# A layer of attention and a quantised FFN: other orders in the first stage, other staging buffers, and V stored as low half, high half, ones

**Trace summary.** How to read it: one execution, slowest core, us unless ns; L and a number is a source line. 1 busy time by engine, 2 the same in 40 slices (tenths; PEclk the granted TensorE clock), 3 DMA queues, 4 the chain that set the end, 5 groups by cost and what they waited for, 6 DMA issues and landing times.

```text
span 1317.9 us, 28743 instructions
## 1 busy us (share of the span) xinstructions
PE 1272.1 (97%) x10727; PEld 699.9 (53%) x10727; DVE 995.6 (76%) x2299; ACT 758.9 (58%) x1307; POOL 838.9 (64%) x570
## 2 busy tenths in 40 slices
PE   7799999999999999999889999999999999999998
PEld 3354444444444445656546556566555665655543
DVE  7665678889896577888768888888888888888221
ACT  5556013122231157888758878878878787877600
POOL 2223233333333247899869999999999999999700
PEclk9899999999999999999989999999999999999999
DMA  8441735546643136586953333343495464332241
GB/s 313 150 81 52 178 113 154 166 122 201 187 137 116 48 73 77 72 137 92 90 128 131 98 114 98 105 151 124 118 188 131 111 173 114 108 96 69 67 144 56
DMA packets 173434, 160.88 MB, mean 122 GB/s; under 512 B 75376, under 2 KB 132976, under 8 KB 173296
## 3 DMA queue, kind: packets, MB, share of 16 engines
q1 hardware_dynamic: 156976, 143.31, 43.2%
q10 hardware_dynamic: 16320, 15.73, 3.8%
HBM read 95.68 MB, written 55.71 MB: 115 GB/s over the span
## 4 chain that ended last, share of the span: by engine, by line
PE 83%; DVE 5%; SPq 4%; ACT 2%; DMA 2%; issue 2%; POOL 2%; POOLq 0%; DVEq 0%; ACTq 0%
PE bank L234 9%; PE bank L235 8%; PE bank L1215 8%; PE bank L236 8%; PE bank L1216 8%; PE bank L1217 8%; PE bank L838 8%; PE bank L1587 7%; PE bank L1615 5%; PE bank L1616 4%; DVE arena L858 2%; PE bank L632 2%; PE bank L633 2%; SPq L1273 2%; PE bank L634 2%
## 5 line engine op out<-in xcount | busy, mean ns | idle before, releaser
L1366 POOL TENSOR_TENSOR arena<-arena 128x768 f16<-128x768 f32 x384 | 627.2, 1662 | 80.7 <-DVE arena L1511 67.3
L855 DVE CUSTOM_DVE_ANT_0 bank<-bank,arena 128x128 f32<-128x128 f32 (+3 forms) x512 | 242.2, 500 | 90.0 <-PE bank L838 89.7
L1441 ACT ACTIVATE arena<-bank 128x512 f32<-128x512 f32 x448 | 262.9, 588 | 81.7 <-PE bank L1587 81.3
L234 PE MATMUL bank<-wslot,xnT_h 128*128 128x512 f16 x640 | 243.7, 381 | 14.0 <-DVE arena L1537 9.8
L1448 ACT ACTIVATE arena<-arena 128x768 f16<-128x768 f32 (+1 forms) x320 | 248.4, 776 | 6.1
L235 PE MATMUL bank<-wslot,xnT_h 128*128 128x512 f16 x640 | 242.6, 379 | 0.0
L236 PE MATMUL bank<-wslot,xnT_l 128*128 128x512 f16 x640 | 242.6, 379 | 0.0
L838 PE MATMUL bank<-arena 96*128 96x512 f16 (+3 forms) x768 | 221.5, 327 | 4.7 <-DVE arena L858 4.7
L1587 PE MATMUL bank<-arena 98*128 98x128 f16 (+3 forms) x1152 | 221.1, 273 | 2.6 <-DMA arena<-arena 2.1
L1019 POOL TENSOR_TENSOR arena<-arena 128x512 f32<-128x512 f32 x32 | 50.5, 1578 | 235.0 <-DVE arena L1085 234.9
L1215 PE MATMUL bank<-xnT_h,arena 128*128 128x512 f16 x512 | 194.6, 380 | 0.0
(11 more groups left out here) (123 smaller groups left out, 1695.2 us busy)
## 6 DMA issues: line engine op xcount, KB each, us to landing
arena<-in_L_attn_x SPq DMA_DIRECT2D x34, 256.0 KB, 3.0
arena<-v_scr SPq DMA_DIRECT2D x64, 130.0 KB, 2.6
q_scr<-arena ACTq DMA_DIRECT2D x64, 128.0 KB
w_scr<-arena SPq DMA_DIRECT2D x32, 256.0 KB, 3.2
arena<-q_scr SPq DMA_DIRECT2D x64, 128.0 KB, 2.6
arena<-k_scr SPq DMA_DIRECT2D x64, 128.0 KB, 2.5
wslot<-w_scr SPq DMA_DIRECT2D x16, 512.0 KB, 4.6
y_scr<-arena SPq DMA_DIRECT2D x32, 256.0 KB, 2.1
```

What stands on the lines that cost most here:

```text
L234: pe.matmul(acc[:], xnT_h[:, c, at], w_h, start=(c == 0), stop=False)
L1366: nc.gpsimd.tensor_tensor(p_l[:, n % 2, cs], p32[:, cs], p_h[:, n % 2, cs], ALU.subtract).then_inc(s_lop, 1)
L1441: act.activation(p32[:, 512 * u:512 * u + 512], src, ACT.Exp, scale=scales[n % H // HG]).then_inc(s_exp, 1)
```

**Old kernel.**

- median of three runs: 1323.01 us (1317.3 to 1323.4)
- profiled execution: 1319.66 us, its span 1317.9 us
- busy, share of the span: TensorE 97%, VectorE 76%, GpSimd 64%, ScalarE 58%
- busy share from 1000 to 1250 us: TensorE 99%, GpSimd 92%, ScalarE 78%, VectorE 78%
- matmuls of the probabilities with V: 2304 of the high half (L1615), 2304 of the low half (L1616), 65 columns each
- from one start to the next, 512 columns: 0.215 us (0.43 us from 48.3 to 51.7 us, from 127.9 to about 130.4 us, and from 665.3 to 669.3 us)
- from one start to the next, 128 columns: 0.056 us (16 transposes in 0.89 us)

**Computes.**

```python
xn = _layernorm(x, axis=-1)                      # x: (2, 1024, 1024), f32
x = x + attn(xn, wq, wk, wv, wo) + ffn(xn, W_q, scale, zero)

# attn: 32 heads of 32, causal
q = rotary((xn @ wq).reshape(b, s, H, HD)); k = rotary((xn @ wk).reshape(b, s, H, HD))
v = (xn @ wv).reshape(b, s, H, HD)
scores = einsum('bqhd,bkhd->bhqk', q, k) / sqrt(HD)
probs = softmax(where(causal, scores, min))
out = einsum('bhqk,bkhd->bqhd', probs, v).reshape(b, s, d) @ wo

# ffn: 4-bit weights in groups of 64
w = ((unpack(W_q).reshape(-1, 64) - zero[:, None]) * scale[:, None]).reshape(1024, 1024)
ffn = einsum('bsi,oi->bso', xn, w)
```

**Change tried.** V is laid out as low half, high half, ones, in the stage of batch 0 and in the staging buffers of batch 1, so that the product of the low half of the probabilities takes the last 33 columns (high half, ones) and leaves out low by low; the product of the high half still takes 65. In the first stage the orders of ScalarE and VectorE are rearranged around tiles 2 to 6 and 12 to 15, and TensorE's transposes follow a table of places. The FFN and output pieces take as staging buffers the places of the second and third buffer of V, no longer those of the first and second. Two waits of ScalarE at head 2 are left out, and the maxima on VectorE are regrouped between its other steps.

```diff
@@ -21,6 +21,8 @@
 PAIRS = B * H
 GROUP = 64
 NG = D // GROUP
+
+
 VW = 2 * HD + 1
 EPS = 1e-5
 
@@ -432,7 +434,7 @@
             def v_high(t):
                 for n in range(2):
                     wait(act, s_v, 2 * t + n + 1)
-                    act.activation(v_st[:, t // 4, 16 * n:16 * n + 16, (t % 4) * VW:(t % 4) * VW + HD],
+                    act.activation(v_st[:, t // 4, 16 * n:16 * n + 16, (t % 4) * VW + HD:(t % 4) * VW + 2 * HD],
                                    banks[4 + 2 * (t % 2) + n][:].rearrange("p (h d) -> p h d", d=HD),
                                    ACT.Copy, scale=v_first_scale[:] if t == 0 else V_SCALE).then_inc(s_vh0, 1)
 
@@ -457,23 +459,39 @@
             for c in range(4, IC):
                 wv_high(c)
             v_high(0)
-            for t in range(1, 8):
-
-                if t > 1:
-                    transposed(2 * t - 2)
-                    v_high(t - 1)
+            transposed(2)
+            v_high(1)
+            deviation(3)
+            normal(3)
+            x_high(3)
+            normal(4)
+            x_high(4)
+            deviation(4)
+            transposed(3)
+            normal(5)
+            x_high(5)
+            normal(6)
+            x_high(6)
+            for t in range(3, 7):
+
+                transposed(2 * t - 2)
+                v_high(t - 1)
                 deviation(t + 2)
                 normal(2 * t + 1)
                 x_high(2 * t + 1)
-                if t > 1:
-                    transposed(2 * t - 1)
-                if t < 7:
-                    normal(2 * t + 2)
-                    x_high(2 * t + 2)
                 if t == 6:
-
-                    act.wait_ge(s_xl, 10)
-                    split_high(act, 0, 0)
+                    deviation(9)
+                transposed(2 * t - 1)
+                normal(2 * t + 2)
+                x_high(2 * t + 2)
+            normal(15)
+            transposed(12)
+            x_high(15)
+            v_high(6)
+
+            act.wait_ge(s_xl, 10)
+            split_high(act, 0, 0)
+            transposed(13)
             transposed(14)
             v_high(7)
             transposed(15)
@@ -542,10 +560,10 @@
                     dve.wait_ge(s_vh0, 2 * t + n + 1)
                     at = (t % 4) * VW
                     nc.vector.scalar_tensor_tensor(
-                        v_st[:, t // 4, 16 * n:16 * n + 16, at + HD:at + 2 * HD],
+                        v_st[:, t // 4, 16 * n:16 * n + 16, at:at + HD],
                         banks[4 + 2 * (t % 2) + n][:].rearrange("p (h d) -> p h d", d=HD),
                         v_first_scale[:] if t == 0 else V_SCALE,
-                        v_st[:, t // 4, 16 * n:16 * n + 16, at:at + HD],
+                        v_st[:, t // 4, 16 * n:16 * n + 16, at + HD:at + 2 * HD],
                         ALU.mult, ALU.subtract).then_inc(s_vl0, 1)
 
             for t in range(2):
@@ -566,32 +584,45 @@
             inverse(2)
             for c in range(1, IC):
                 wv_low(c)
-            for t in range(1, 8):
-
-                if t > 1:
-                    transposed(2 * t - 2)
-                    v_low(t - 1)
+            v_low(0)
+            transposed(2)
+            stat(3)
+            stat(4)
+            variance(3)
+            inverse(3)
+            v_low(1)
+            stat(5)
+            stat(6)
+            variance(4)
+            transposed(3)
+            inverse(4)
+            for t in range(3, 7):
+
+                transposed(2 * t - 2)
+                v_low(t - 1)
                 if t == 5:
                     scales_from(dve, chain, 1, QK[0], QK[0] + 2, banks[7])
                     group_scale(dve, chain, 0).then_inc(s_up, 1)
                 stat(2 * t + 1)
-                if t < 7:
-                    stat(2 * t + 2)
+                stat(2 * t + 2)
                 variance(t + 2)
                 inverse(t + 2)
-                if t == 1:
-                    v_low(0)
-                if t > 1:
-                    transposed(2 * t - 1)
+                if t == 6:
+                    stat(15)
+                    variance(9)
+                transposed(2 * t - 1)
                 if t == 3:
                     raw_max(dve, 0, 0)
                     raw_max(dve, 0, 1).then_inc(s_gm, 1)
                 if t == 4:
                     rows_to_diagonal(dve, chain, 1, QK[0], QK[0] + 2, banks[7])
-                if t == 7:
-
-                    dve.wait_ge(s_xl, 12)
-                    split_low(dve, 0, 0)
+            inverse(9)
+            transposed(12)
+            v_low(6)
+
+            dve.wait_ge(s_xl, 12)
+            split_low(dve, 0, 0)
+            transposed(13)
             transposed(14)
             v_low(7)
             transposed(15)
@@ -661,6 +692,9 @@
                 if c == 5:
                     transposes(2)
 
+
+            TRANSPOSED_AFTER = {(2, 1, 5): 3, (3, 0, 3): 4, (3, 1, 1): 5, (4, 1, 1): 7, (5, 1, 1): 9, (6, 1, 1): 11,
+                                (7, 0, 5): 13, (7, 1, 5): 14}
             for t in range(2, 8):
                 pe.wait_ge(s_th, t + 1)
                 pe.wait_ge(s_tl, t + 1)
@@ -673,16 +707,17 @@
                         ins = v_chunk(t, n, c)
                         if c == IC - 1:
                             ins.then_inc(s_v, 1)
-                        if n == 1 and c == 1:
-                            transposes(2 * t - 1)
-                            if t == 4:
-
-                                pe.wait_ge(s_vl0, 8)
-                                pe.wait_ge(s_gm, 1)
-                                max_to_rows(pe, QK[0], QK[0] + 2, banks[7])
+                        if (t, n, c) in TRANSPOSED_AFTER:
+                            transposes(TRANSPOSED_AFTER[t, n, c])
+                        if (t, n, c) == (4, 1, 1):
+
+                            pe.wait_ge(s_vl0, 8)
+                            pe.wait_ge(s_gm, 1)
+                            max_to_rows(pe, QK[0], QK[0] + 2, banks[7])
                 if t == 4:
                     diagonal_to_all(pe, 1, QK[0], QK[0] + 2, banks[7])
-                transposes(2 * t)
+                if 2 < t < 7:
+                    transposes(2 * t)
             transposes(15)
 
 
@@ -732,9 +767,9 @@
         q_st = words(0, 2048).bitcast(F16).rearrange("p (k s) -> p k s", k=4)
         k_st = words(2048, 2048).bitcast(F16).rearrange("p (k s) -> p k s", k=4)
         v_in = words(20544, 1040).bitcast(F16).rearrange("p (k t c) -> p k t c", k=4, t=2)
-        stage = words(21584, 1040).rearrange("p (k n) -> p k n", k=2)
-        y_st = stage[:, :, 0:512]
         v_stage = [words(at, 520).bitcast(F16).rearrange("p (h c) -> p h c", h=16) for at in (21584, 22104, 26704)]
+
+        y_st = [words(22104, 512), words(26704, 512)]
         ident32 = words(22624, 128)
         mT_h = arena[0:QT, 22752:22880].bitcast(F16).rearrange("p (k s) -> p k s", k=2)
         mT_l = arena[0:QT, 22880:23008].bitcast(F16).rearrange("p (k s) -> p k s", k=2)
@@ -879,7 +914,7 @@
         def v_high(act, p):
             wait(act, s_f, p + 1)
             wait(act, s_vw[p % 3], 16 * (p // 3))
-            act.activation(v_stage[p % 3][:, :, 0:HD], piece_bank(p)[:].rearrange("p (h d) -> p h d", d=HD),
+            act.activation(v_stage[p % 3][:, :, HD:2 * HD], piece_bank(p)[:].rearrange("p (h d) -> p h d", d=HD),
                            ACT.Copy, scale=V_SCALE).then_inc(s_vh, 1)
 
         def chunk_out(eng, n, part, ab, src):
@@ -1256,9 +1291,9 @@
                     sp.dma_start(v_scr[1, 16 * half:16 * half + 16, (tile - 8) // 4, :, r:r + VW].rearrange("h p c -> p h c"),
                                  v_stage[p % 3]).then_inc(s_vw[p % 3], 16)
                 elif p < FIRST_O:
-                    sp.dma_start(y_scr[tile, half], y_st[:, p % 2]).then_inc(s_yw[p % 2], 16)
+                    sp.dma_start(y_scr[tile, half], y_st[p % 2]).then_inc(s_yw[p % 2], 16)
                 else:
-                    sp.dma_start(out_tiles[tile, :, 512 * half:512 * half + 512], y_st[:, p % 2]).then_inc(s_yw[p % 2], 16)
+                    sp.dma_start(out_tiles[tile, :, 512 * half:512 * half + 512], y_st[p % 2]).then_inc(s_yw[p % 2], 16)
 
             def load_slot(kind, half, quarter, pieces_done):
                 wait(sp, s_f, pieces_done)
@@ -1457,11 +1492,6 @@
             act.wait_ge(s_rot, 2 * NGRP * CH)
             act.wait_ge(s_jl, JOBS)
             for n in range(PAIRS):
-                if n == 2:
-
-                    for k in range(2):
-                        act.wait_ge(s_st[k], 64 * NGRP * CH // 2)
-                        act.wait_ge(s_js[k], 32 * JOBS // 2)
                 if n + AHEAD - 1 < FIRST_F:
                     v_high(act, n + AHEAD - 1)
                 exps(n, 0)
@@ -1523,18 +1553,18 @@
                 acc = piece_bank(p)
                 if p < FIRST_F:
                     wait(dve, s_vh, p + 1)
```

(16 more changed lines are left out.)

**Predicted.** The prediction took TensorE, busy 97% of the span, to bound the kernel. Its terms summed as 10 + 12 + 2 + 10 = 34 us, from 1323.0 to 1289 us, in a range of 1266 to 1303.

**Effect.** Change in run time: -2.4%.

The changed kernel takes 1288.56 us (median of four runs, 1288.05 to 1289.45) against 1321.18 us for the kernel before beside it: 0.9757 of its time, 95% interval 0.973 to 0.9784. The profiled execution took 1288.05 us, its span is 1286.2 us, 31.7 us shorter than before.

What follows compares the result with a forecast made beforehand.

Steps and rivals of the forecast that it cites:

- the four terms, forecast as 10, 12, 2 and 10 us: First-stage order 10 us, FFN staging buffers 12, ScalarE's waits at head 2 2, narrower product 10; sum 34 us.
- What bounds the kernel: Whole kernel: TensorE, busy 97% of the span, bounds it; the change is worth what leaves its steps and waits.
- The first stage, 10 us of a possible 13: Batch 0's reordering acts on TensorE waits of 7.3, 1.8 and 1.2 us and half rate behind; 10 of 13 us counted.
- new stops at tile 3: First stage: only 10 of 13 us counted, since tile 3's chain through all engines now follows more closely.
- The staging buffers of the FFN, 12 us: First FFN piece: removes the 9.8 us wait for VectorE's buffer write and about 2 us of half rate, together 12.
- one and two heads earlier: FFN staging: the new buffers were stored one and two heads earlier, which removes the first piece's 9.8 us wait.
- ScalarE's waits at head 2, 2 us of 2.7: Head 2: dropping ScalarE's waits there gives perhaps 2 of the 2.7 us.
- The narrower product, 4 ns or 10 us: Low product on 33 columns: 4 ns taken for each of 2304 matmuls, about 10 us; called the open term.
- a line through larger sizes, 16 ns for 33 columns: Narrower product: line through 512 and 128 columns gives 16 ns, saving 15 ns on 2304 matmuls, 34 us.
- a floor near 31 ns: Narrower product: each matmul has its own weight load, so a floor near 31 ns may bind and save nothing.
- GpSimd, busy 92%, "leaves room for that": Between 1000 and 1250 us: GpSimd, busy 92%, leaves room for the narrower product's gain of about 10 us.
- The floor that the Trainium skill gives for 1 to 64 columns: Narrower product: floor of about 25 ns, estimated as 14 us here; no row before shows it.

**Why the prediction was right, and where its terms were not.**

The forecast was 1289 us, and the kernel took 1288.6 us. The forecast gain was 34 us; the two spans differ by 31.7 us and the medians by 32.6. The main cause of the gain is that stops of TensorE are gone, together with the stretches at 1.2 GHz behind them: 23.6 of the 31.7 us, net of what came back (10.8 in the first stage, 8.7 at heads 15 to 17, 4.1 at head 2). The narrower product adds about 6.5 us. That the total came out so close was luck: of the four terms, forecast as 10, 12, 2 and 10 us, the traces show 10.8, 8.7, 4.1 and 6.5, and the errors in part cancelled.

In what follows a head is one turn of the third stage's loop over the 64 pairs of batch and head, timed in TensorE's starts. "Group heads" are the two in each four behind the low half of a finished group of four heads on GpSimd, and the others are ordinary.

1. *What bounds the kernel.* TensorE was said to bound it, and the change to be worth what it takes off TensorE's own steps and waits. That held on the whole: TensorE is busy 98% of the shorter span, and the parts of the difference are found between TensorE's starts. It did not hold in the group heads (point 6).

2. *The first stage, 10 us of a possible 13.* The old stops and the half rate behind them cost 13 us, and 3 were kept back for new stops at tile 3. The size was right: the first Q and K product starts 9.7 us earlier (0.6 us of it because the first tile was ready earlier), and 1.1 us of half rate behind it is gone. The stops of 7.3, 1.8 and 1.2 us vanished. The new stops came, but not in the place named: they are where the scale of the Q and K weights is made, two of 1.8 and 1.4 us between starts. With the old orders put back alone, the old stops were back and the first score unit came 12.4 us later; the kernel took 1294.8 us, 6.3 us more in the median and 9.3 us more in the profiled execution, as heads 16 and 17 and the end of the kernel were shorter then.

3. *The staging buffers of the FFN, 12 us.* The step was right and its other side was missed. Head 15 lost 12.1 us (23.34 to 11.24 us). But head 16 got 3.7 us longer (11.71 to 15.38): the transfer of its row maxima took 8.1 us, and TensorE stopped for 2.3 us and then ran at 1.2 GHz for 3.4 us. Over heads 15 to 17 the term is 8.7 us. The new buffers put alone into the kernel before gave the same picture, 11.9 us less at head 15 and 4.3 us more at head 16, and 1309.8 against 1317.0 us. The old wait had kept the two apart: before, the last V store landed at 664.3 us and these row maxima were issued at 669.8 us; after, they are issued 10 us behind the two last V stores, with other loads between, 512 KB of weights the last. Which of these transfers holds them up was not tried. The loss also varies: in five other runs with the new buffers head 16 took 11.6 to 12.9 us. The prediction had the new buffers' last stores one and two heads earlier; that holds for one of them, stored one head earlier (637.0 us), while the two last V stores went out together (648.6 and 649.1 us).

4. *ScalarE's waits at head 2, 2 us of 2.7.* Undersized: head 2 took 15.38 us and takes 11.25, 4.1 us less. Only 2.1 of the 2.7 us stood at head 2; the other 0.6, at head 1, are there after too. What the term left out is the half rate behind the stop: eight starts 0.43 us apart, from 502.2 to 505.6 us, cost 1.7 us. The cost varies: with the new buffers alone put into the kernel before, which keeps those waits, the stop was 1.5 us, the clock stayed up, and head 2 took 13.10 us. Leaving the waits out was not tried alone. In every run that leaves them out head 2 was no longer than an ordinary head, with the first stage's old orders and with 65 columns too.

5. *The narrower product, 4 ns or 10 us.* The saving for a matmul was undersized and its worth in time oversized. Both matmuls of a pair are now followed sooner: the next one started 32.5 ns after the high product and 29.2 ns after the low one, and now starts after 29.2 and 26.5 ns. That is 6 ns for a pair or 14 us of TensorE's work, where the term had 4 ns. The prediction had set a line through larger sizes, 16 ns for 33 columns, against a floor near 31 ns. A floor is there, but lower: with the product cut to 9 columns, the distance behind it was 28.6 ns, not less than with 33, and the kernel took 1287.5 us. Yet only the ordinary heads turned the saving into time. With the product back on 65 columns and all else changed, ordinary heads took 11.48 us against 11.24, and the group heads 11.55 and 12.03 us against 11.57 and 12.00: 6.3 us from 27 ordinary heads, 0.2 us from 24 group heads. In that run the kernel took 1293.9 us.

6. *GpSimd, busy 92%, "leaves room for that".* This step failed: GpSimd was said not to stand in the way of the narrower product, and in the group heads it took the gain away. It is busy 92% on the mean, but once in four heads it computes the low half of a finished group (2.15 us), and in the heads behind it VectorE's cast of the last 1152 probabilities takes 1.74 us instead of 0.75 in one and about 1.0 in the other. With that group instruction cut to an eighth of its columns, the casts of 1.74 us vanished from the heads in the middle, the 24 group heads took 270.1 us instead of 282.2, and the kernel 1270.0 us. So GpSimd's group instruction is the cause. How it acts, by stretching the cast or by making GpSimd itself late, is not separated. With the cast written as a reduction, which took 1.34 us in every head, the heads were even (11.56 to 11.71 us), but they were longer, which gives GpSimd time too, and the kernel took 1294.0 us. The Trainium skill, "SBUF — State Buffer", Who interferes with whom, has VectorE and GpSimd share a pair of ports as an exclusive lock; the trace agrees as far as the cast goes: it took 0.75 us in the 23 heads where no GpSimd instruction overlapped it, and up to 1.92 us in others.

7. *The end.* Nothing was forecast there. The last products took 68.4 us instead of 66.8, since the clock fell to 1.2 GHz behind a stop of TensorE of 2.2 us that both traces have. Nothing in the change touches that stretch, five runs with variants of either kernel had the same stop and kept the clock, and why it fell here is open.

The floor that the Trainium skill gives for 1 to 64 columns ("TensorE: Matmul & The Clock Gate", Back-to-back issue gap, about 25 ns) would have made 14 us of the narrow product, by an estimate from the 31 ns before. The traces come near that floor, 26.5 ns at 33 columns and 28.6 at 9, and show the 14 us of TensorE's work; what reached the end is less than half of it.

**What to carry to other kernels.**

A gain on the busiest engine counts only in the stretches where no other engine is behind: read the loop's period turn by turn, not its mean, since here two turns in four turned almost none of the gain into time. Before a long wait is taken away, look at what else it keeps in order, as here row maxima that had been issued only after the V stores had landed, and whose transfer became the next stop. Price a stop of TensorE with the stretch of half rate that can follow it (1.7 us behind the one of 2.1 us at head 2), and a matmul below 65 columns by a measured distance between starts, not by its columns.

**What the runs showed of the hardware that was not expected.**

- The narrower low product shortened the distance behind the high product too: the low product started 29.2 ns after the 65-column high product when it had 33 columns itself, and 32.5 ns after it when it had 65.
- Nine columns (28.6 ns to the next start) cost more than 33 (26.5 ns).
- The same stop of 2.2 us at the end left the clock at 2.4 GHz in six traces and dropped it to 1.2 GHz for 3.4 us in one.
- The same cast of 128 by 1152 elements took 0.75 us with no GpSimd instruction beside it and up to 1.92 us beside one; the slower reduction took 1.34 to 1.35 us in all 64 heads.
